# One exponential over both score branches of a head, in a fused attention and expert layer

**Profile.** One profiled execution on the slowest core, in us unless ns is written; L12 is line 12 of the kernel. 1 busy time (PEld: TensorE's weight loads), 2 busy tenths in 40 slices (PEclk: granted clock), 3 DMA queues, 4 the chain that ended last, 5 costly groups with the idle time before them and its releaser, 6 DMA issues.

```text
span 1543.3 us, 41374 instructions
## 1 busy us (share of the span) xinstructions
PE 1360.0 (88%) x12036; PEld 1052.6 (68%) x12036; DVE 1175.7 (76%) x4337; ACT 902.2 (58%) x2398; POOL 774.1 (50%) x1217
## 2 busy tenths in 40 slices
PE   4566369967999999999999999999999999999996
PEld 3455257844677776777777777777777777777775
DVE  5665344437788888888888888888888888888883
ACT  4444134635566666666666656666666666666663
POOL 2444610204355556565655656555656565565654
PEclk9777589989999999999999999999999999999999
DMA  8333142223111010101010100001010101010000
GB/s 247 114 110 107 60 99 71 82 63 103 43 27 28 21 35 12 39 7 38 7 38 14 37 20 26 24 21 35 12 39 7 38 7 38 14 36 19 26 12 11
DMA packets 107296, 68.80 MB, mean 45 GB/s; under 512 B 31488, under 2 KB 98048, under 8 KB 107232
## 3 DMA queue, kind: packets, MB, share of 16 engines
q1 hardware_dynamic: 102880, 59.10, 13.8%
q0 software_dynamic: 4352, 8.92, 1.9%
HBM read 39.92 MB, written 27.66 MB: 44 GB/s over the span
## 4 chain that ended last, share of the span: by engine, by line
PE 33%; ACT 20%; issue 12%; POOL 10%; DVE 2%; POOLq 0%; SPq 0%; ACTq 0%; DMA 0%; DVEq 0%
ACT prob L1550 7%; PE dn L1372 6%; PE av L1372 6%; ACT qt L1545 6%; PE pj L1219 5%; POOL prob L1865 5%; PE sc L1345 3%; POOL yrow L1893 2%; PE mx L1388 2%; ACT qt L1519 2%; ACT vw L1505 2%; PE mx L1331 2%; PE sc L1346 1%; ACT kw L1519 1%; PE mx L1295 1%
## 5 line engine op out<-in xcount | busy, mean ns | idle before, releaser
L1865 POOL TENSOR_SCALAR_AFFINE_SELECT prob<-prob 128x256 f32<-128x256 f32 x512 | 228.6, 470 | 356.3 <-ACT prob L1550 355.8
L1703 DVE CUSTOM_DVE_ANT_0 junk<-mx,const 128x128 bf16<-128x128 f32 (+1 forms) x1024 | 303.3, 352 | 41.3 <-PE mx L1296 39.9
L1550 ACT ACTIVATE prob<-sc 128x384 f32<-128x384 f32 x512 | 235.2, 485 | 104.3 <-PE sc L1346 100.9
L1545 ACT COPY qt<-mx 32x256 f32<-32x256 f32 x256 | 92.8, 363 | 210.5 <-PE mx L1331 205.8
L1345 PE MATMUL sc<-qt,k 128*128 128x256 f32 x512 | 164.6, 403 | 16.0 <-ACT prob L1550 14.4
L1857 POOL TENSOR_TENSOR tok_k<-rcos_k,rsin_k 128x256 f32<-128x256 f32 x128 | 118.2, 945 | 112.7 <-DVE rsin_k L1646 112.7
L1345 PE MATMUL sc<-qt,kw 128*128 128x256 f32 x512 | 156.7, 388 | 0.0
L1372 PE MATMUL dn<-prob,const 128*32 128x128 f32 (+1 forms) x2048 | 138.9, 333 | 8.2 <-POOL prob L1865 5.8
L1665 DVE COPY qt<-pj 32x256 f32<-32x256 f32 x256 | 107.8, 421 | 13.8 <-PE pj L1225 5.9
L1670 DVE COPY kw<-pj 32x256 f32<-32x256 f32 x256 | 107.8, 421 | 8.0
L1372 PEld LDWEIGHTS dn<-prob,const 128*32 128x32 f32 x2048 | 59.1, 108 | 77.9 <-POOL prob L1865 30.8
(11 more groups left out here) (250 smaller groups left out, 3515.4 us busy)
## 6 DMA issues: line engine op xcount, KB each, us to landing
xin<-xs_d SPq DMA_DIRECT2D x71, 64.0 KB, 1.8
ys_d<-ty SPq DMA_DIRECT2D x71, 64.0 KB, 1.7
xt_d<-xhl SPq DMA_DIRECT2D x16, 256.0 KB, 2.6
nt_d<-nhl SPq DMA_DIRECT2D x16, 256.0 KB, 3.0
a_nt<-nt_d SPq DMA_DIRECT2D x16, 256.0 KB, 2.6
a_nk<-nt_d SPq DMA_DIRECT2D x16, 256.0 KB, 2.6
a_xt<-xt_d SPq DMA_DIRECT2D x16, 256.0 KB, 2.7
vc<-vs_d SPq DMA_DIRECT2D x256, 4.0 KB, 1.5
```

The costliest lines, as they stand in the source:

```text
L1545: nc.scalar.copy(qt[g % 2][D:P, i, :], mx[0][i * 32:(i + 1) * 32, 0:T]).then_inc(s["mrow"], 1)
L1550: nc.scalar.activation(prob[g % 2][:, i, j, :], sc[:, j, 0:TQ], ACT.Exp, scale=SCALE).then_inc(s["exp_done"], 1)
L1703: nc.vector.tensor_tensor_reduce(out=junk[:, n, 0:width], in0=bank[:, at:at + width], in1=cst("mask")[:, T - width:T], scale=1.0, scalar=- ...
L1865: ins = nc.gpsimd.affine_select(out=at[j], in_=at[j], compare_op=ALU.is_ge, fill=0.0, base=0, pattern=[[0, 2], [1, P]], channel_multiplier=-1)
```

**Timings so far.**

| | before |
|---|---|
| median of 3 runs | 1545.94 us |
| the profiled execution, timed | 1545.36 us |
| span of its profile | 1543.3 us |
| TensorE matmuls busy | 1360.0 us (88%) |
| VectorE busy | 1175.7 us (76%) |
| ScalarE busy | 902.2 us (58%) |
| GpSimd busy | 774.1 us (50%) |
| exponentials of `sc` into `prob` | 512, 235.2 us busy, 485 ns each |

**Reference program.**

```python
def _attn(q, k, v, causal):
    scale = 1.0 / math.sqrt(q.shape[-1])
    s = jnp.einsum('bhqd,bhkd->bhqk', q, k) * scale
    if causal:
        mask = jnp.tril(jnp.ones((Tq, Tk), dtype=bool))
        s = jnp.where(mask, s, jnp.finfo(s.dtype).min)
    return jnp.einsum('bhqk,bhkd->bhqd', jax.nn.softmax(s, axis=-1), v)
...
a1 = _attn(q, k1, v1, causal=True)
a2 = _attn(q, ks, vs, causal=False)
a3 = _attn(q, kw, vw, causal=True)
out = g[:, 0] * a1 + g[:, 1] * a2 + g[:, 2] * a3
```

**Modification.** A head's two branches get one exponential over both banks, 128 x 2 x 384, in place of two. It waits for the scores of both branches. The scores of the next head wait for that one exponential, ahead of their first branch. The second branch of head 3 moves ahead of the second and third group of rough scores, beside the first branch. The other lines follow the new count of `exp_done`.

```diff
-        EXPS = 2 * HG + 1
+        EXPS = HG + 1
 ...
-                        if i or j == 0:
-                            pe.wait_ge(s["exp_done"], (st + 1) * EXPS + (2 * i + j - 1 if i else 0))
-                        elif next_copied:
+                        if j == 0:
+                            pe.wait_ge(s["exp_done"], (st + 1) * EXPS + i)
+                        elif i == 0 and next_copied:
                             pe.wait_ge(s["kn_copied"], (st + 2) * HG)
 ...
-                    pe.wait_ge(s["exp_done"], (st + 1) * EXPS + 2 * HG - 1)
+                    pe.wait_ge(s["exp_done"], (st + 1) * EXPS + HG)
 ...
-                        scores(b, g, 3, [0])
+                        scores(b, g, 3, range(2))
                         if g == 1 and not first:
                             pe.wait_ge(s["out_ready"], b)
                         if prep:
                             rough(*n, 1)
                             rough(*n, 2)
-                        scores(b, g, 3, [1])
 ...
-                            pe.wait_ge(s["exp_done"], (step(b, g) + 1) * EXPS + 2 * HG)
+                            pe.wait_ge(s["exp_done"], (step(b, g) + 1) * EXPS + HG)
 ...
                 def exps(b, g, i):
-                    for j in range(2):
-                        act.wait_ge(s["sc_ps"], step(b, g) * 2 * HG + 2 * i + j + 1)
-                        nc.scalar.activation(prob[g % 2][:, i, j, :], sc[:, j, 0:TQ], ACT.Exp, scale=SCALE).then_inc(s["exp_done"], 1)
+                    act.wait_ge(s["sc_ps"], (step(b, g) * HG + i + 1) * 2)
+                    nc.scalar.activation(prob[g % 2][:, i, :, :], sc[:, :, 0:TQ], ACT.Exp, scale=SCALE).then_inc(s["exp_done"], 1)
 ...
-                    wait_alone(pool, s["exp_done"], (step(b, g) + 1) * EXPS + 2 * i + 2, s["pgate"])
+                    wait_alone(pool, s["exp_done"], (step(b, g) + 1) * EXPS + i + 1, s["pgate"])
```

**Predicted.** It took TensorE to work in turns with VectorE's maxima and GpSimd's masks, so delays reaching either cost time. 46 x 0.33 + 15 x 0.1 = 17 us, less some slack, gave 1560 us, range 1548 to 1571.

**Effect.** New time over old: 1.0247, so slower.

The changed kernel takes 1585.12 us (median, 1583.72 to 1586.17) against 1546.22 us: a ratio of 1.0247, 95% interval 1.0229 to 1.0265. It is 38.9 us slower, beyond the range of 1548 to 1571 us.

What follows compares the result with a forecast made beforehand.

Steps and rivals of the forecast that it cites:

- two mechanisms: A delay at the head of a step costs time if it reaches VectorE's maxima or GpSimd's masks.
- the sum's second term: Steps with little GpSimd work, one in four: 0.1 us longer each, counted as 15 x 0.1 us.
- TensorE's own delay: By the maxima nearly gone, as head 3's second branch fills TensorE's 0.42 us wait for the bf16 window keys.
- What ScalarE saves: Joint exponential on ScalarE: 0.80 us against 0.85 us for the pair, saving only 0.05 us.
- Head 1's start: Head 1's first matmul waits for head 0's joint exponential, so it starts 0.3 us later.
- Head 2's exponential: Joint exponential of head 2 ends at 6.44 against 5.84 before, 0.6 us later; GpSimd's third mask waits for it.
- GpSimd's delay: GpSimd's 0.6 us passes through the denominators to the sixth rough scores; about 0.3 us reaches the step's end, 46 x 0.33.
- The strongest case to the other side: GpSimd's delay is absorbed and TensorE's filled wait shortens 61 steps by 0.1 us: 1540 us; chance of over 0.2% faster 0.09.

**Why the prediction was wrong.**

The forecast was 1560 us, slower by 14 us; the kernel takes 1585.12 us, slower by 38.9. The direction and one of two mechanisms held. The step that failed is the sum's second term, 0.1 us for "the step with little GpSimd work", where the trace shows 1.17 us, and behind it the statement that TensorE's own delay is nearly gone when VectorE's maxima need its rough scores.

The attention runs in 64 steps, each with four heads (0 to 3). Below, a "projection step" is the one step in four in which TensorE also projects the output of the sequence and GpSimd has little to do; the other three are the "ordinary steps". Times of events are counted from the start of a step's first reciprocal. The third and fourth mask are GpSimd's work on heads 2 and 3; the denominators wait for the fourth.

The main cause: one exponential over both banks starts only when the second branch is multiplied, and it frees the banks for the next head only when it has done both. On its own, with the order of the matmuls as before, it takes the kernel from 1545.82 to 1576.76 us, 30.9 of the 39 us; with two exponentials that start as their banks fill, and only the release of the banks joint, the kernel takes 1558.3 us, so late release is 12.5 of it. The new order of the matmuls on its own takes it to 1556.27 us, 10.4 us. The two parts add up to 41.3 us, more than the 38.9 of both together: with the old order the selected tokens' scores also wait for head 3's late joint exponential (0.25 us), and with the new order they don't.

- **What ScalarE saves was forecast as 0.05 us a head: right, and worth nothing here.** The pair took 0.85 us and the joint one takes 0.79 to 0.81.
- **Head 1's start was forecast as 0.3 us later: right.** TensorE waits 0.53 us for head 0's exponential in place of 0.21, and starts 0.32 us later.
- **Head 2's exponential was forecast to end 0.6 us later: it is 0.82.** The forecast carried 0.3 us from head 1 to head 2 and left out that head 2's scores wait for a joint exponential too (head 1's, which ends at 3.59 us; they start at 3.64 in place of 3.25). Its last matmul ended 0.49 us later (5.21 in place of 4.72 us after the reciprocal), and 0.33 us more comes from starting after it.
- **GpSimd's delay was forecast to cost 0.33 us in three steps of four: the size came out, 0.35 to 0.37, in part by luck.** The third mask starts 0.82 us later, but runs in 0.77 us in place of 1.21, so it ends 0.38 us later. From there the delays have one size: the fourth mask starts 0.37 us later, the rough scores behind the denominators 0.37, and the step is 0.36 us longer. With the old order put back under the joint exponential VectorE started early again and the step stayed at 18.11 us, with the denominators waiting 0.37 us for the fourth mask. But GpSimd is not alone: with the fourth mask out of the way the changed step is still 17.97 us, against 17.75 before the change. 46 to 48 such steps make 17 us.
- **TensorE was forecast to get back 0.42 us of waiting for the bf16 window keys and to be nearly in time for the maxima: wrong.** The 0.42 us wait is indeed gone, but head 3's scores start 0.93 us later and both branches now stand ahead of the rough scores, so these come 1.02 us later and the maxima 0.71 us later. In the ordinary steps half of that was hidden: with the fourth mask moved ahead of GpSimd's work on the experts' rows in both kernels (1518.95 and 1572.18 us), the change costs 0.71 us a step and 53.2 us in all. Before the change the denominators of those steps waited 0.54 us for GpSimd, after it 0.20 us: that wait took up about half of the new delay.
- **The projection step was forecast at 0.1 us: it is 1.17.** It has no idle wait for the window keys, since the output projection fills that time, and GpSimd does little in it. Head 3's wait for the joint exponential costs 0.48 us and the branch moved ahead 0.65 to 0.67, and the sum passes undiminished to the rough scores (+1.16), the maxima (+1.16) and the step's end. Moving the branch alone lengthens this step by 0.67 us and no other; the joint exponential alone lengthens it by 0.80 us, since the selected tokens' scores then wait as well. Sixteen times 1.17 is 18.7 us, where the forecast had 1.5; that is most of the miss.
- **The strongest case to the other side**, 1540 us with GpSimd's delay absorbed, failed at both ends: GpSimd's delay was not absorbed in the ordinary steps, and TensorE had no gain left.
- **I read my rows from one kind of step** and gave the other the rest. The projection step's own timeline before the change showed no idle time of TensorE ahead of the rough scores, so nothing there could take up a delay.

What stays open: in the changed kernel GpSimd's mask and VectorE's maxima hold the denominators within 0.14 to 0.33 us of each other, so its 0.36 us can't be given to one of them alone. Sixteen rounds of four steps make 36 of the 38.9 us; the other 3 were not traced. And how the 18 us of the joint exponential that late release does not explain divide between the late start and the single instruction was not tried apart (the selected tokens' wait is part of it), though the latter's own duration is no longer than the pair's.

**What to carry to other kernels.**

Two instructions on two banks are a pipeline: the first starts while the second bank is filled and frees its own bank while the second is read. Joining them saves a fixed cost (0.05 us here) and takes away both overlaps (0.82 us by the third head), so here it would have paid only where neither bank was waited for. Where steps of a loop differ, take the sum from each kind by itself: an idle wait that absorbs a delay in three of them may be filled in the fourth. And an engine whose wait ends last hides the delay of another: a change costs more once that wait is mended (38.9 us became 53.2), and here the mending alone, one mask put ahead of the experts' work, gave 26.4 us.

**What the runs showed of the hardware.**

- **GpSimd's select and VectorE's cast slow each other.** The third mask of a head, two selects of 128x256, took 1.21 us where VectorE's cast `kwb<-kw` ran beside it, and that cast 0.93 us; moved apart by the change they take 0.77 and 0.69 us. It is not so with every VectorE instruction: beside VectorE's copies `qt<-pj` out of PSUM (1019.33 to 1021.11 us in the kernel before) the first mask took 0.77 us (from 1019.71). Over the kernel the mean select fell from 470 to 407 ns. The Trainium skill, page "GPSIMD Engine Reference", section "1. Specifications", says that GpSimd shares its SBUF interfaces with VectorE and that there is contention with some of VectorE's instructions; the trace agrees, 1.21 against 0.77 us.
- **An activation that reads two PSUM banks costs no more than its length says:** 807 ns for 768 elements, against 0.80 us from the durations for 256 and 512 in one bank each. The Trainium skill, page "ScalarE: Activation LUTs", section "What ACT_TABLE_LOAD costs", gives 186 ns and 0.833 ns an element for an instruction with immediate scale and bias, which is an estimate of 826 ns for 768 elements; the trace's 807 is near it. By the page's overlap of 93 ns for neighbours an estimate for the pair is 919 ns; the trace has 0.85 us, and the measurement decides.
